# Halves of a projection around the scores of a self-attention, and expert biases by one product with the shares

### What does this kernel compute?

```python
# first layer, experts: the two best of 8, and a shared one
scores = softmax(xt @ gate_w.T)
top_vals, top_idx = lax.top_k(scores, 2)
combine = sum(one_hot(top_idx, 8) * top_vals[..., None], axis=1)
h = silu(xt @ W1 + B1) * (xt @ W3 + B3)
y = y + c[:, None] * (h @ W2 + B2)            # for each expert, c its column of combine
z = silu(xt @ sw1 + sb1) * (xt @ sw3 + sb3) @ sw2 + sb2
x = x + y + z
# second layer, self-attention: 16 heads, q and k 32 wide, v 256 wide
cp = leaky_relu(x @ Wc.T + bc)
scores = einsum('bqhd,bkhd->bhqk', q, k) / SCALE
out = einsum('bhqk,bkhd->bqhd', softmax(scores), v)
x = x + leaky_relu(out @ Wo.T + bo)
```

### What was edited?

In the second self-attention the last two of the eight value products of group 0 go behind the transpositions of that group. The projection of the last head of a group no longer ends the group: it goes into the next one, half of its tokens ahead of the scores and half behind them (in the last group, where there are no scores, both halves follow each other). Loads and splits of weights on the other engines follow that order. In the experts the routed units have no bias product in the down product; in its place the shared units multiply a transposed table of shares (the share of each routed expert for each token, one for the shared expert) with the table of down biases. The table is made in unit 0, behind the slots, and transposed by TensorE between the hidden rows of unit 0 and the up product of unit 1.

```diff
@@ head_attention, banks
+        LATE = 2 if wide else 0
-        order = [...] + [("v", 0, n) for n in range(VN)]
+        order = [...] + [("v", 0, n) for n in range(VN - LATE)]
-                order += qs + ts + ss
+                order += qs + ts + [("v", 0, n) for n in range(VN - LATE, VN) if g == 0] + ss
@@ ScalarE
                     outputs(g, 0)
+                    if g:
+                        split_o(HG * g + 1)
...
                         split_o(HG * g + 4)
-                        split_o(HG * g + 5)
@@ TensorE
-            def project(g, n):
+            def project(g, n, tiles=range(NT)):
...
-                for t in range(NT):
+                for t in tiles:
...
-                if not last:
+                if not last and tiles[-1] == NT - 1:
                     mm.then_inc(o_used, 1)
...
-            for n in range(VN):
+            for n in range(VN - LATE):
                 values(0, n)
...
                     turn(g)
+                    if g:
+                        project(g - 1, HG - 1, range(0, NT // 2))
+                    else:
+                        for n in range(VN - LATE, VN):
+                            values(0, n)
                     if not last:
                         scores(g + 1)
+                    if g:
+                        project(g - 1, HG - 1, range(NT // 2, NT))
...
-                    project(g, HG - 1)
+                    if last:
+                        project(g, HG - 1)
@@ experts, ScalarE
+            def shares_high():
+                act.wait_ge(share_ready, 2)
+                act.wait_ge(share_turned, 1)
+                act.activation(share_T[0:NE, :], ps_w[0:NE, :], ACT.Copy).then_inc(share_hi_ready, 1)
+                act.activation(share_T[DH:DH + NE, :], ps_w[0:NE, :], ACT.Copy).then_inc(share_hi_ready, 1)
@@ VectorE
+            def give_shares():
+                tt(slots[:, :, :], mine[:, 0, :, :], mine[:, 1, :, :], ALU.add)
+                dve.wait_ge(share_ready, 2)
+                dve.tensor_tensor(share[:, :, 0:NR], pr[:, :, :], slots[:, :, :], ALU.mult).then_inc(share_ready, 1)
...
             give_slots()
+            give_shares()
             hidden_low(0)
             bias_low(2, b2_sb)
+            bias_again()
             low(dve, 0, 2)
+            shares_low()
@@ TensorE
-                biased(ps_y[:, u % 2, :], w, 2, u == 0 or u >= SHARED).then_inc(down_done, 1)
+                if u < SHARED:
+                    if u == 0:
+                        pe.wait_ge(share_T_ready, 2)
+                        pe.wait_ge(bias_ready, 3)
+                    mm = pe.matmul(ps_y[:, u % 2, :], share_T[:, u * P:u * P + P], bias[:, 2, :], start=False, stop=True)
+                mm.then_inc(down_done, 1)
...
                 turn_hidden(u)
+                if u == 0:
+                    pe.wait_ge(share_ready, 3)
+                    for t in range(NT):
+                        mm = pe.transpose(ps_w[0:NE, t * P:t * P + P], share[:, t, :], ident[:, :])
+                    mm.then_inc(share_turned, 1)
                 if u + 1 < UNITS:
                     up(u + 1)
```

More of the change, by code:

```diff
@@ L425, in head_attention @@
         x_ahead, y_added, y_bent, x_ready = m.sem("x_ahead"), m.sem("y_added"), m.sem("y_bent"), m.sem("x_ready")
-        order = [("q", 0, 0), ("q", 0, 1), ("s", 0, 0), ("s", 0, 1)] + [("v", 0, n) for n in range(VN)]
+        LATE = 2 if wide else 0
+        order = [("q", 0, 0), ("q", 0, 1), ("s", 0, 0), ("s", 0, 1)] + [("v", 0, n) for n in range(VN - LATE)]
         if not wide:
@@ L523, in _ @@
                     load_o(sp, HG * g + 2)
+                    load_v(sp, 2 * g + 3)
                     load_o(sp, HG * g + 3)
-                    load_v(sp, 2 * g + 3)
                     load_o(sp, HG * g + 4)
@@ L652, in _ @@
                         wv_low(2 * g + 3)
+                    if g:
+                        wo_low(HG * g + 1)
                     if g < NG - 2:
@@ L658, in _ @@
                         wo_low(HG * g + 4)
-                        wo_low(HG * g + 5)
                 pool_after(pool)
@@ L744, in _ @@
                         queries_keys(g + 1)
+                    if g == 0:
+                        for n in range(VN - LATE, VN):
+                            values(0, n)
                     below_maximum(g + 1)
@@ L966, in experts @@
         hT_hi, hT_lo = m.sb("hT_hi", [P, KT, P], F32R), m.sb("hT_lo", [P, KT, P], F32R)
+        share, share_T = m.sb("share", [P, NT, NE]), m.sb("share_T", [P, TOK], F32R)
         small_loaded, gate_hi_ready, gate_ready, logits_done, router, router_exp = (m.sem(n) for n in (
@@ L975, in experts @@
         scattered, lg_ready, pick_ready = m.sem("scattered"), m.sem("lg_ready"), m.sem("pick_ready")
+        share_ready, share_turned, share_hi_ready, share_T_ready = (m.sem(n) for n in (
+            "share_ready", "share_turned", "share_hi_ready", "share_T_ready"))
         w_hi_ready, w_ready, first_low_ready = m.sem("w_hi_ready"), m.sem("w_ready"), m.sem("first_low_ready")
@@ L1040, in early_pool @@
             pool.memset(ones[:, :], 1.0).then_inc(constant, 1)
+            pool.memset(as_f32(share_T[:, :]), 0.0).then_inc(share_ready, 1)
+            pool.memset(share[:, :, NR:NE], 1.0).then_inc(share_ready, 1)
             pool.memset(chosen[:, NT, :], 0.0).then_inc(constant, 1)
@@ L1158, in _ @@
                 hidden_high(u)
+                if u == 0:
+                    shares_high()
                 if 1 <= u - 1 < SETS:
@@ L1379, in bias_low, with shares_low, bias_again @@
                 dve.tensor_tensor(bias[DH:DH + NE, i, :], of, as_f32(bias[0:NE, i, :]), ALU.subtract).then_inc(bias_ready, 1)
+            def give_shares():
+                tt(slots[:, :, :], mine[:, 0, :, :], mine[:, 1, :, :], ALU.add)
+                dve.wait_ge(share_ready, 2)
+                dve.tensor_tensor(share[:, :, 0:NR], pr[:, :, :], slots[:, :, :], ALU.mult).then_inc(share_ready, 1)
+            def shares_low():
+                dve.wait_ge(share_hi_ready, 2)
+                dve.tensor_tensor(share_T[S:S + NE, :], ps_w[0:NE, :], as_f32(share_T[0:NE, :]), ALU.subtract).then_inc(share_T_ready, 1)
+            def bias_again():
+                dve.wait_ge(bias_ready, 3)
+                dve.tensor_copy(bias[S:S + NE, 2, :], as_f32(bias[0:NE, 2, :])).then_inc(share_T_ready, 1)
             dve.wait_ge(gate_hi_ready, 1)
@@ L1518, in down @@
                     for n, (a, v) in enumerate(three(hT_hi[:, k, :], hT_lo[:, k, :], w_hi[2][w % 2][:, k, :], w_lo[2][w % 2][:, k, :])):
-                        pe.matmul(ps_y[:, u % 2, :], a, v, start=(k == 0 and n == 0), stop=False)
-                biased(ps_y[:, u % 2, :], w, 2, u == 0 or u >= SHARED).then_inc(down_done, 1)
+                        mm = pe.matmul(ps_y[:, u % 2, :], a, v, start=(k == 0 and n == 0), stop=(u >= SHARED and k == KT - 1 and n == 2))
+                if u < SHARED:
[4 more added lines that the diff above has]
+                mm.then_inc(down_done, 1)
             pe.wait_ge(gate_ready, 1)
@@ L2483, in __init__ @@
         self.keys = at("keys", [P, 2, S2P], 215840)
-        self.bq, self.bk, self.bv = at("bq", [P, NG], 228672), at("bk", [P, NG], 228704), bv
+        self.bq, self.bk, self.bv = at("bq", [P, NG], 229152), at("bk", [P, NG], 229184), bv
         self.cmax = at("cmax", [P, HG, 4], 228736)
```

### What does the profiler show before the change?

The page is one execution under the profiler, slowest core; times in us unless marked ns, Lnnn a source line. Parts: engine busy times, 40 slices in busy tenths (PEclk is TensorE's granted clock), DMA queues, the critical chain, the costliest instruction groups (busy, mean ns, idle before and its releaser), DMA issues. The chain is left out here.

```text
span 1701.1 us, 31322 instructions
## 1 busy us (share of the span) xinstructions
PE 1584.0 (93%) x13067; PEld 1241.8 (73%) x13067; DVE 954.3 (56%) x1728; ACT 670.4 (39%) x1004; POOL 297.1 (17%) x221
## 2 busy tenths in 40 slices
PE   6997869999899999999999999999996899997898
PEld 3454758888768878788887878888875787785665
DVE  3233667888636556554655646455466845444765
ACT  2222344777414435233343533434334213212553
POOL 0002223345210000000000000000002424314552
PEclk9997989999999999999999999999997999999899
DMA  9975035999711303022130312204003221212530
GB/s 346 371 249 183 28 124 211 350 365 354 250 39 40 79 8 93 19 68 51 39 79 1 81 38 60 59 25 99 1 2 137 87 78 60 100 38 75 175 118 25
DMA packets 92169, 195.82 MB, mean 115 GB/s; under 512 B 11495, under 2 KB 46951, under 8 KB 83710
## 3 DMA queue, kind: packets, MB, share of 16 engines
q1 hardware_dynamic: 88990, 183.68, 33.1%
q0 software_dynamic: 3040, 10.15, 1.5%
HBM read 182.61 MB, written 11.20 MB: 114 GB/s over the span
## 5 line engine op out<-in xcount | busy, mean ns | idle before, releaser
L1817 DVE CUSTOM_DVE_ANT_0 ahead_pr<-cross_ps_s,ahead_mask 128x400 f32<-128x400 f32 (+2 forms) x256 | 134.5, 571 | 78.1 <-PE cross_ps_s L1949 77.7
L1938 PE MATMUL cross_ps_r<-ahead_wv_hi,ahead_T_hi 128*128 128x512 f32 (+1 forms) x416 | 171.3, 412 | 2.5 <-PEq L71 2.5
L1929 PE MATMUL cross_ps_r<-ahead_T_hi,ahead_wk_hi 128*128 128x400 f32 (+1 forms) x480 | 171.7, 358 | 0.0
L1929 PE MATMUL cross_ps_r<-ahead_T_lo,ahead_wk_hi 128*128 128x400 f32 (+1 forms) x480 | 166.1, 346 | 0.0
L1929 PE MATMUL cross_ps_r<-ahead_T_hi,ahead_wk_lo 128*128 128x400 f32 (+1 forms) x480 | 165.6, 345 | 0.0
L1938 PE MATMUL cross_ps_r<-ahead_wv_lo,ahead_T_hi 128*128 128x512 f32 (+1 forms) x416 | 165.0, 397 | 0.0
L1938 PE MATMUL cross_ps_r<-ahead_wv_hi,ahead_T_lo 128*128 128x512 f32 (+1 forms) x416 | 165.0, 397 | 0.0
L1730 ACT ACTIVATE ahead_keys<-cross_ps_r,ahead_bk 128x400 f32<-128x400 f32 (+1 forms) x120 | 71.5, 596 | 216.2 <-PE cross_ps_r L1929 216.0
L1807 DVE TENSOR_TENSOR ahead_vals<-cross_ps_r,ahead_bv 128x512 f32<-128x512 f32 (+1 forms) x104 | 71.7, 689 | 145.0 <-PE cross_ps_r L1938 142.1
L1749 ACT ACTIVATE ahead_pT<-cross_ps_r 128x512 f32<-128x512 f32 (+1 forms) x184 | 88.5, 514 | 161.5 <-PE cross_ps_r L1961 160.9
L2502 POOL TENSOR_SCALAR ahead_mask<-ahead_mask 128x1601 f32<-128x1601 int32 x8 | 18.1, 2268 | 702.5 <-DMA ahead_mask<-in_mask 680.9
(11 more groups left out here) (395 smaller groups left out, 3252.6 us busy)
## 6 DMA issues: line engine op xcount, KB each, us to landing
moe_raw<-in_w SPq DMA_DIRECT2D x48, 1024.0 KB, 7.2
ctx_raw_T<-in_ctxT SPq DMA_DIRECT2D x24, 1024.0 KB, 14.6
ahead_raw_T<-in_ctxT SPq DMA_DIRECT2D x43, 400.0 KB, 4.0
ctx_rows_first<-in_ctxN SPq DMA_DIRECT2D x8, 1024.0 KB, 10.2
att_raw_v<-in_a_wv SPq DMA_DIRECT2D x8, 1024.0 KB
att_raw_o<-in_a_wo SPq DMA_DIRECT2D x16, 512.0 KB, 4.3
ahead_raw_T<-in_ctxT SPq DMA_DIRECT2D x16, 402.0 KB, 6.8
ahead_mask<-in_mask SPq DMA_DIRECT2D x16, 400.2 KB, 5.2
```

The costliest lines, as they stand in the source:

```text
L1817: dve.tensor_tensor_reduce(pr[:, h, cols], ps_s[:, h, 0:CHV[c]], neg[:, cols], 1.0, LOW, ALU.add, ALU.max, cmax[:, h, c:c + 1]).then_inc(m ...
L1929: mm = pe.matmul(ps_r[:, at, 0:CHW[c]], w, t, start=(k == 0 and n == 0), stop=(k == KT - 1 and n == 2))
L1938: mm = pe.matmul(ps_r[0:r, at, :], t, w, start=(k == 0 and n == 0), stop=(k == KT - 1 and n == 2))
```

### How fast was the old version?

| | |
|---|---|
| time, median of 3 runs | 1700.02 us (1698.26 to 1702.77) |
| the profiled execution: its own time, its span | 1702.87 us, 1701.1 us |
| TensorE busy | 1584.0 us, 93% |
| VectorE, ScalarE, GpSimd busy | 954.3, 670.4, 297.1 us |
| granted TensorE clock, mean | 0.968 |
| 300 to 430 us (experts): TensorE busy, clock, DMA share | 129.78 of 130 us, 1.00, 0.93 to 0.96 |
| 1346 to 1360 us (self-attention, scores of group 1): the same | 10.02 of 14 us, 0.76, 0.34 |
| 1360 to 1397 us (self-attention, the rest of group 0): the same | 37.00 of 37 us, 1.00, 0.22 |

### Faster or slower?

The edit hardly moved the run time (-0.41%).

The changed kernel takes 1693.03 us (median of 20 runs, 1688.75 to 1699.49) against 1700.05 us before (20 runs, 1695.19 to 1705.9). The ratio is 0.9959 with a 95% interval of 0.9946 to 0.9971, so 7.0 us less, between 4.9 and 9.2.

The account below looks back on a forecast made before the run. TensorE was taken to set the pace of both stages. About 16 us gained in the attention against 2.5 us lost in the experts gave -13.5 us, so 1687 us, with 1681 to 1695 as the range.

Parts of the forecast that it names:

- The waits around the scores are filled, and the clock stays up: Second self-attention, groups 1 and 2: projection halves outlast the waits they fill; 5.5 us back in group 1, as much in 2.
- Group 0, where two value products stand ahead of the scores, gives 3 us: Second self-attention, group 0: value products only ahead of the scores, longest gap 3.00 us without releaser; 3 us counted as gain.
- The last group gives 2 us: Second self-attention, last group: the change should give 2 us.
- The experts end 2.5 us later: Experts: next unit starts 3.4 us late, slower clock costs some 2.5 us, bias products save 3.4; end about 2.5 us longer.
- The 3.4 us of the bias products: Experts: 15 routed units lose a bias product each at 0.23 us, saving 3.4 us of a full TensorE.
- The other side: Clock falls anyway, 3 us gap recurs, experts' stall costs 6 us, transfers keep bias gain: about 1702 us; slower 0.03.

### Why was the prediction right in direction and twice too large?

The main cause of the gain is the projection of the last head, split into two halves around the scores of the next head group: it fills the two waits of TensorE there, and the clock no longer falls behind them. Groups 1 and 2 of the second self-attention went from 63.25 and 63.77 us to 57.71 and 57.72 us, and the attention's part of the change alone took 1692.68 us against 1700.4, 8.2 us less by the ratio of the runs (5.1 to 11.1). The prediction had 1687 us, 13.5 us less; the time is 1693.03, 7.0 us less, inside the range of 1681 to 1695.

- **The waits around the scores are filled, and the clock stays up: right.** Foretold were 5.5 us back in each of groups 1 and 2. Over two traces of the old attention and four of the new, group 1 gains 5.2 us and group 2 gains 5.3. Before the change TensorE idled 2.08 us ahead of the scores and 1.1 to 1.2 us behind them, and the value products that followed started at 1.2 GHz, half the full clock: 2 to 9 of them went at 0.43 us a step. Afterwards there is no wait and no slow product in either group, and the granted clock is 1.00 from there to the attention's end. The Trainium skill, "TensorE: Matmul & The Clock Gate", section "Part 1: The HAM clock gate (the "warmup" mystery)", says that the throttled state is the default and that activity lifts it, and gives 426.7 ns as the step of a 512-column product in the cold state; the trace agrees with 0.43 us.
- **Group 0, where two value products stand ahead of the scores, gives 3 us: this step failed.** It loses some 3 us instead: 60.9 and 65.2 us in two executions of the old attention, 65.2, 67.5 and 65.6 us in three of the new one (two value products more and a projection less, 0.15 us less work). That is a miss of about 6 us, and the forecast was 6.5 us too large; the figure is rough, as the two old executions differ by 4.3 us themselves. Two things went into the error. The longest gap counted as gain, 3.00 us without a releaser, was of that one execution: in another execution of the same attention code it is missing, and so it is in all four of the new code. And the late value products hold up a load. The next value bias may only be loaded once the last late value product has been evicted, and the next value weights are asked for behind it on the same load queue. They went out at 1347.55 us, 1.3 us ahead of the first attended values instead of 6.0. ScalarE waited 13.45 us for them, not 5.28, with the eviction of the attended values behind that split, and TensorE waited 2.81 and 2.33 us. With those weights asked for ahead of the bias and nothing else changed, both waits went, group 0 took 59.6 us, 3.5 us less than the mean of the two old executions, and the kernel took 1685.51 us. The prediction followed TensorE alone and did not ask what the moved products release. On ScalarE the Trainium skill, same page, section "Architectural detail: the array is 16× 32×32, not 1× 128×128", says that it takes its instructions strictly in order; the trace agrees, with an eviction that follows the split at 1356.66 us.
- **The last group gives 2 us: near.** It gives 1.2.
- **The experts end 2.5 us later: mechanism right, size off.** TensorE did wait for the shares of the experts before it transposed them (2.42 us, the next unit's first product 3.0 us later than before, counted from the gate, where 3.4 was foretold), and the clock fell behind the wait: eight products at 0.43 instead of 0.23 us a step, 1.6 us where 2.5 was foretold. From the first up product of the first unit to the first routed one TensorE took 36.2 us in both traces of the old experts and 40.7 us in all three with this stall: 4.5 us, where 3.4 and 2.5 were foretold. With the transposition moved into the middle of the next up product, wait and slow products went, and the experts took 193.4 us instead of 198.1. The 3.4 us of the bias products were gained: without TensorE's waits for gathered rows and their split, the stretch from the first to the last routed up product, in which 13 of the 15 lie, is 140.8 to 141.3 us without them and 144.4 and 144.5 with them. These waits differ from trace to trace, from 0.2 to 2.9 us; both ends are of the same old code. The pair of traces of the two kernels shows the experts 2.6 us longer, which looks like the foretold 2.5; that is luck, as another trace of the old experts took 198.9 us, longer than any of the new ones. The experts' part alone measured 1698.97 us against 1700.4, 0.9 us less by the ratio (3.2 less to 1.4 more): its cost and its gain nearly cancel, and the foretold 2.5 us more lie outside.
- **The other side:** that the clock would fall around the scores in spite of the filling did not happen in groups 1 and 2 in any of four traces. It did in group 0 in one of them, with the attention's part alone: behind a wait of 1.31 us the attended values took 1.98 us instead of 1.16. The gap of 3.00 us did not recur; other waits came.

By these traces the steps come to -5.2 - 5.3 + 3 - 1.2 us for the four groups and about +1 us for the experts, some 8 us less, near the 7.0 measured. That the time lies inside the range does not bear out the sum: group 0 went the other way, by nearly the whole difference, and the smaller misses, of which the experts' is the largest, roughly cancel. In the profiled executions of the two kernels the attention gained 13.7 us. That pair flattered it, as the same old code took 259.8 us in one execution and 252.5 in another. What stays open: behind the attention, the rest of the kernel took 138.3 and 139.1 us with the old attention and 139.4 to 141.4 with the new one, with different granted clocks (0.92 and 0.90 against 0.88 to 0.91). Whether that is chance was not tried. Nor was it tried what makes the 3.00 us gap, nor what the two mends, the earlier load and the transposition inside the up product, give together. Ahead of group 0 the change leaves two waits of 1.50 and 1.17 us and 20 products at half clock, in all six traces.

### What carries over to other kernels?

Fill a wait with work that is already at hand, on both sides of the small products, and the clock is kept as well as the time of the wait: here 3.1 to 3.3 us of waiting were worth 5.3 us. When a product moves later, look up every semaphore that its eviction raises, and what stands behind those waits on the load queue and on the other engines: here a load that waited for its buffer held back the load behind it, and asking for that one first took the kernel from 1693.03 to 1685.51 us. Read a gap without a releaser in a second execution before counting it as gain, and put the transposition of a late result between two long products, not ahead of both (here the experts went from 198.1 to 193.4 us in the traces).

### What did the runs show of the hardware that was not expected?

The same attention code, but for the addresses of two small biases, differed by 7.3 us between two executions (259.8 and 252.5 us): one had 3.00 and 1.50 us of TensorE idle time with no releaser among the attended values, the other neither. In both gaps a 16 KB block of instructions was on its way (from 1350.90 to 1351.79 and from 1535.08 to 1536.04 us), but the trace has 17 such blocks in this attention and only two such gaps, so what makes them stays open. The number of products at half clock behind the same wait also changed: 5 and 9 in groups 1 and 2 of one, 6 and 2 of the other. With the waits filled, four executions agreed to 0.01 us on both groups: 57.71 or 57.72 us.
